# Post-LN decoder layer on one core: TensorE's two loops written out, tile 6's scores moved into the weighing, the attention result copied by PSUM banks, and two buffers for the first half of the keys

**Profiler page.** The page is one execution under the profiler, slowest core; times in us unless marked ns, Lnnn a source line. Parts: engine busy times, 40 slices in busy tenths (PEclk is TensorE's granted clock), DMA queues, the critical chain, the costliest instruction groups (busy, mean ns, idle before and its releaser), DMA issues. The chain is left out here.

```text
span 2069.9 us, 59303 instructions
## 1 busy us (share of the span) xinstructions
PE 1766.1 (85%) x24330; PEld 1281.1 (62%) x24331; DVE 1164.6 (56%) x2279; ACT 773.7 (37%) x1679; POOL 496.5 (24%) x652
## 2 busy tenths in 40 slices
PE   7988888889889888889888957999999815999997
PEld 5666666666566666666666645777677513667675
DVE  5665566566566566556566734766666531455553
ACT  4444444445444444444444521334334301122221
POOL 1111131111121111121111112443444243233332
PEclk8998999999899899889899988999999956999999
DMA  7423334233243242243242322111111074201110
GB/s 230 116 71 91 80 93 99 69 90 90 68 118 75 71 105 65 71 112 78 71 105 65 89 68 71 51 51 52 51 51 51 1 290 164 96 29 32 33 33 15
DMA packets 110287, 169.21 MB, mean 82 GB/s; under 512 B 15016, under 2 KB 75767, under 8 KB 109784
## 3 DMA queue, kind: packets, MB, share of 16 engines
q1 hardware_dynamic: 104472, 146.37, 26.0%
q0 software_dynamic: 5280, 13.80, 2.1%
q10 hardware_dynamic: 288, 5.24, 0.6%
HBM read 67.68 MB, written 31.49 MB: 48 GB/s over the span
## 5 line engine op out<-in xcount | busy, mean ns | idle before, releaser
L510 DVE TENSOR_REDUCE nmax<-S 128x1 f32<-128x640 f32 (+7 forms) x512 | 364.1, 753 | 329.4 <-PE S L335 322.3
L449 ACT ACTIVATE prob<-S,nmax 128x640 f32<-128x640 f32 (+7 forms) x512 | 375.7, 739 | 395.5 <-DVE nmax L510 395.5
L331 PE MATMUL S<-ks,qs 64*128 64x512 f32 (+3 forms) x1536 | 349.1, 567 | 47.0 <-ACT prob L449 46.0
L367 PE MATMUL O<-x2r,vrep 32*64 32x256 f32 (+4 forms) x8192 | 315.2, 296 | 55.1 <-issue 54.3
L367 PE MATMUL O<-turned,vrep 32*64 32x256 f32 (+4 forms) x8192 | 316.0, 296 | 8.4 <-issue 8.4
L367 PEld LDWEIGHTS O<-x2r,vrep 32*64 32x64 f32 x8192 | 269.2, 133 | 53.7 <-issue 35.5
L367 PEld LDWEIGHTS O<-turned,vrep 32*64 32x64 f32 x8192 | 268.9, 133 | 34.2 <-issue 34.2
L331 PEld LDWEIGHTS S<-ks,qs 64*128 64x128 f32 x1536 | 139.5, 203 | 174.9 <-issue 99.1
L525 DVE STREAM_TRANSPOSE x2r<-prob 128x512 f32<-128x512 f32 (+3 forms) x256 | 152.1, 594 | 151.6 <-PE O L367 151.6
L259 POOL TENSOR_TENSOR ob<-ob,xin 128x1024 f32<-128x1024 f32 x32 | 75.2, 2350 | 642.1 <-ACT ob L463 642.1
L313 PE MATMUL O<-ot,wh 128*128 128x512 f32 x512 | 180.9, 432 | 16.8 <-issue 16.8
(11 more groups left out here) (158 smaller groups left out, 2388.6 us busy)
## 6 DMA issues: line engine op xcount, KB each, us to landing
vrep<-v SPq DMA_DIRECT2D x512, 128.0 KB, 2.4
ot<-attention_t SPq DMA_DIRECT2D x8, 2048.0 KB, 8.1
w<-in_ffn_W SPq DMA_DIRECT2D x16, 1024.0 KB, 9.7
wraw<-in_attn_W_qkv SPq DMA_DIRECT2D x64, 192.0 KB, 3.1
attention_t<-ob SPq DMA_DIRECT2D x16, 512.0 KB, 2.7
attention_t<-ob SPq DMA_DIRECT2D x128, 64.0 KB, 1.7
sorted_rows<-zero SPq DMA_DIRECT2D x1, 5148.0 KB, 18.2
x2r<-sorted_rows POOLq DMA_DIRECT2D x39, 132.0 KB, 2.4
```

The source lines that it names most:

```text
L331: pe.matmul(S[h][:, at], qs[rows, t * P:(t + 1) * P], ks[rows, keys], start=True, stop=True)
L367: mm = pe.matmul(O[h * D:(h + 1) * D, a, cols], vrep[rows, par, q, k, h * D:(h + 1) * D], x[h][rows, at, k % 4, q, :], start=(k == 0 and q ...
L449: act.activation(prob[:, h, PROB_AT[t]:PROB_AT[t] + (t + 1) * P], S[h][:, base:base + (t + 1) * P], ACT.Exp, bias=nmax[:, t, h:h + 1], acc ...
L510: dve.tensor_reduce(nmax[:, t, h:h + 1], S[h][:, base:base + (t + 1) * P], AX.X, ALU.max, negate=True).then_inc(max_ready, 1)
```

**Timings so far.**

| | before |
|---|---|
| median of 3 runs | 2065.72 us (2055.31 to 2068.05) |
| profiled execution, its own time | 2071.54 us |
| its span | 2069.9 us |
| mean granted TensorE clock | 0.916 |
| TensorE matmuls busy | 1766.1 us (85%) |
| TensorE weight loads busy | 1281.1 us (62%) |
| VectorE busy | 1164.6 us (56%) |
| ScalarE busy | 773.7 us (37%) |
| instructions / of them TensorE's | 59303 / 24330 matmuls, 24331 loads |
| instruction queue q8 | 216 packets, 3.54 MB |

**Reference program.**

```python
def attn(inputs, W_qkv, W_out):                # B=4, L=1024, H=16, D=64
    q, k, v = jnp.split(inputs @ W_qkv, 3, axis=-1)   # then (b, l, H, D)
    score = jnp.einsum('bihd,bjhd->bijh', q, k) / D ** 0.5
    masked_score = score * mask + 1e+30 * (mask - 1.0)    # mask: lower triangle
    wmat = jax.nn.softmax(masked_score, axis=2)
    out = jnp.einsum('bijh,bjhd->bihd', wmat, v).reshape(b, l, H * D)
    return out @ W_out
x = _layernorm(x + attn(x, W_qkv, W_out))
x = _layernorm(x + cross_attention(x, ctx))
x = _layernorm(x + top1_experts(x))
```

**Modification.** In both TensorE programs the loop is replaced by a Python `for`, so that all 32 iterations and all 8 token groups are emitted in a row; the other engines keep their loops. In an iteration the scores of tile 6 are issued after tile 5 of the weighing instead of after tile 7. `expo` of tile 6 then waits for the turned tile 4, since both use the same columns of `prob`, and VectorE takes the row maxima of tile 6 ahead of turning tiles 4 and 5. `put` copies by pairs of banks (0 and 1, then 2 and 3) instead of by halves of the columns of all four; TensorE waits for the first copy only, projects Q0 and K0 of the next iteration into banks 1 and 0, then makes the scores of tile 7, then V0 and V1 behind the second copy. The first half of the keys has two buffers, by the parity of the iteration, so that K0's copy of n+1 can be made while tile 7 of n still reads its keys. ScalarE's copies follow the same order.

```diff
--- before.py
+++ after.py
@@ -58,7 +58,8 @@
         wl = sb("wl", [P, 2, KT, 2, P], F32R)
         qs = sb("qs", [P, L])
-        ks = sb("ks", [P, L])
+
+        ks = sb("ks", [P, 3, 512])
         v = sb("v", [P, LT, P])
@@ -84,7 +85,7 @@
         S = [ctx.enter_context(nc.psum_tensor(f"S{i}", [P, L], F32)) for i in range(2)]
         O = ctx.enter_context(nc.psum_tensor("O", [P, 4, 512], F32))
-        V0, Q0, K0, V1, K1, Q1 = range(6)
+        Q0, K0, V0, V1, K1, Q1 = range(6)
         BANK = {V0: 2, Q0: 1, K0: 0, V1: 3, K1: 0, Q1: 1}
         zero = sb("zero", [P, ROW])
@@ -117,6 +118,10 @@
         o_out = [sem("o_out0"), sem("o_out1")]
         block = ctx.enter_context(nc.Block())
+        def done(k, u):
+
+            return (V0, V1, Q0, K0).index(u) + 1 if isinstance(k, int) and k == 0 and u < K1 else 6 * k + u + 1
+
         wv = w_qkv.rearrange("(kt p) (three c) -> p kt three c", p=P, three=3)
         def wait(eng, signal, count):
@@ -314,7 +319,7 @@
                                        start=(m == 0), stop=(m == len(terms) - 1))
                 mm.then_inc(pr_ready, 1)
-            def scores(n, t):
+            def scores(n, par, t):
                 if t == 0:
                     pe.wait_ge(qk_ready, 4 * n + 2)
@@ -325,16 +330,18 @@
                 for c in range((width + 511) // 512):
                     n_cols = min(width - 512 * c, 512)
                     at = slice(base + 512 * c, base + 512 * c + n_cols)
-                    keys = slice(512 * c, 512 * c + n_cols)
+                    keys = slice(0, n_cols)
+                    part = par if c == 0 else 2
                     for h in range(2):
                         rows = slice(h * D, h * D + D)
-                        pe.matmul(S[h][:, at], qs[rows, t * P:(t + 1) * P], ks[rows, keys], start=True, stop=True)
-                for part in range(2):
+                        pe.matmul(S[h][:, at], qs[rows, t * P:(t + 1) * P], ks[rows, part, keys],
+                                  start=True, stop=True)
+                for m in range(2):
                     for h in range(2):
                         rows = slice(h * D, h * D + D)
-                        mm = pe.matmul(S[h][:, base + t * P:base + (t + 1) * P], identq[rows, part], maskq[rows, part],
+                        mm = pe.matmul(S[h][:, base + t * P:base + (t + 1) * P], identq[rows, m], maskq[rows, m],
                                        start=False, stop=True, skip_group_check=True)
-                        if part == 1:
+                        if m == 1:
                             mm.then_inc(s_ready, 1)
             def spread(n, par, last=False):
@@ -371,16 +378,16 @@
                 if tiles[-1] == LT - 1:
                     mm.then_inc(o_ready, 1)
-            for u in (V0, Q0, K0, V1):
+            for u in (V0, V1, Q0, K0):
                 if u == V0:
                     pe.wait_ge(w_in[0], 32)
                 if u in (V0, V1):
                     pe.wait_ge(x_in[u // V1], 16)
                 else:
-                    pe.wait_ge(split0, 1 + u)
+                    pe.wait_ge(split0, 2 + u)
                 project(0, 0, u)
-            scores(0, 0)
-            scores(0, 1)
+            scores(0, 0, 0)
+            scores(0, 0, 1)
             def iteration(n, par, first, last):
                 before = (lambda *tiles: None) if first else (lambda *tiles: weigh(n - 1, 1 - par, tiles))
@@ -390,8 +397,8 @@
                 if not first:
                     spread(n - 1, 1 - par)
                 project(n, par, Q1)
-                scores(n, 2)
-                scores(n, 3)
+                scores(n, par, 2)
+                scores(n, par, 3)
                 if not first:
                     pe.wait_ge(x_ready, 16 * n)
                     pe.wait_ge(v_in, 256 * n)
@@ -399,29 +406,34 @@
                     pe.wait_ge(qk_ready, 4 * n + 4)
                     pe.wait_ge(rb_ready, 2 * n)
                 before(0)
-                scores(n, 4)
+                scores(n, par, 4)
                 before(1, 2)
-                scores(n, 5)
-                before(3, 4, 5, 6, 7)
-                scores(n, 6)
+                scores(n, par, 5)
+                before(3, 4, 5)
+                scores(n, par, 6)
+                before(6, 7)
                 if not last:
                     if not first:
-                        pe.wait_ge(put_ready, 2 * n)
+                        pe.wait_ge(put_ready, 2 * n - 1)
                     else:
                         pe.wait_ge(qk_ready, 4)
-                        pe.wait_ge(v_ready, 2)
                     pe.wait_ge(split, 2 * n + 1)
-                    project(n + 1, 1 - par, V0)
                     project(n + 1, 1 - par, Q0)
-                scores(n, 7)
-                if not last:
                     pe.wait_ge(split, 2 * n + 2)
                     project(n + 1, 1 - par, K0)
+                scores(n, par, 7)
+                if not last:
+                    if first:
+                        pe.wait_ge(v_ready, 2)
+                    else:
+                        pe.wait_ge(put_ready, 2 * n)
+                    project(n + 1, 1 - par, V0)
                     project(n + 1, 1 - par, V1)
-                    scores(n + 1, 0)
-                    scores(n + 1, 1)
-
-            pairs(pe, iteration)
+                    scores(n + 1, 1 - par, 0)
+                    scores(n + 1, 1 - par, 1)
+
+            for n in range(NI):
+                iteration(n, n % 2, n == 0, n == NI - 1)
             spread(NI - 1, 1, True)
             pe.wait_ge(x_ready, 16 * NI)
             pe.wait_ge(rb_ready, 2 * NI)
@@ -429,23 +441,26 @@
         @block.scalar
         def _(act):
-            def keep(k, u):
-                act.wait_ge(pr_ready, 6 * k + u + 1)
-                cols = slice((u // K1) * 512, (u // K1 + 1) * 512)
-                act.activation((ks if u in (K0, K1) else qs)[:, cols], O[:, BANK[u]], ACT.Copy,
+            def keep(k, par, u):
+                act.wait_ge(pr_ready, done(k, u))
+                to = ks[:, par] if u == K0 else ks[:, 2] if u == K1 else qs[:, 0:512] if u == Q0 else qs[:, 512:1024]
+                act.activation(to, O[:, BANK[u]], ACT.Copy,
                                scale=1.0 if u in (K0, K1) else D ** -0.5).then_inc(qk_ready, 1)
             def values(k, u):
-                act.wait_ge(pr_ready, 6 * k + u + 1)
+                act.wait_ge(pr_ready, done(k, u))
                 wait(act, v_in, 256 * k)
                 act.activation(v[:, 4 * (u // V1):4 * (u // V1) + 4, :],
                                O[:, BANK[u]].rearrange("p (a c) -> p a c", c=P), ACT.Copy).then_inc(v_ready, 1)
-            def expo(n, t, heads=(0, 1)):
+            def expo(n, t):
                 base = (t % 2) * 512 if t < 4 else 0
-                for h in heads:
+                for h in range(2):
                     act.wait_ge(max_ready, 16 * n + 2 * t + h + 1)
+                    if t == 6:
+
+                        act.wait_ge(x_ready, 16 * n + 8 + h + 1)
                     act.activation(prob[:, h, PROB_AT[t]:PROB_AT[t] + (t + 1) * P], S[h][:, base:base + (t + 1) * P],
                                    ACT.Exp, bias=nmax[:, t, h:h + 1],
                                    accum_out=sums[:, t, h:h + 1]).then_inc(p_ready, 1)
@@ -460,8 +475,8 @@
             def put(n):
                 act.wait_ge(o_ready, n + 1)
                 for c in range(2):
-                    act.activation(ob[:, 4 * c:4 * c + 4].rearrange("p t (a j) -> p t a j", j=32),
-                                   O[:, :, c * P:(c + 1) * P].rearrange("p a (t j) -> p t a j", j=32),
+                    act.activation(ob[:, :, c * D:(c + 1) * D].rearrange("p t (a j) -> p t a j", j=32),
+                                   O[:, 2 * c:2 * c + 2, 0:256].rearrange("p a (t j) -> p t a j", j=32),
                                    ACT.Copy).then_inc(put_ready, 1)
             act.wait_ge(w_in[0], 32)
@@ -470,32 +485,30 @@
                 act.activation(wh[:, 0, :, qk, :], wraw[:, 0, :, qk, :], ACT.Copy).then_inc(high0, 1)
                 act.wait_ge(x_in[c], 16)
                 act.activation(xh[:, :, cols], xf[:, :, cols], ACT.Copy).then_inc(high0, 1)
-            for u in (V0, Q0, K0, V1):
+            for u in (V0, V1, Q0, K0):
                 if u in (V0, V1):
                     values(0, u)
                 else:
-                    keep(0, u)
+                    keep(0, 0, u)
             def iteration(n, par, first, last):
                 expo(n, 0)
                 if not first:
                     spread_copy(n - 1)
                 expo(n, 1)
-                keep(n, K1)
-                keep(n, Q1)
+                keep(n, par, K1)
+                keep(n, par, Q1)
                 for t in (2, 3, 4, 5):
                     expo(n, t)
                 if not first:
                     put(n - 1)
                 expo(n, 6)
                 if not last:
```

(34 more changed lines are left out.)

**Forecast.** The prediction took TensorE, idle nearly always for "issue", to bound self-attention. From 2066 us it took 105 for the loop turns and 75 for the new order inside iterations: 1886 us, 8 times in 10 between 1845 and 1930.

**Outcome.** Run time went down by 6.9%.

The changed kernel takes 1918.14 us (1913.17 to 1923.65, 4 runs) beside 2060.51 us for the kernel before: a ratio of 0.9314, 95% interval 0.9258 to 0.9369. The forecast was 1886 us, between 1845 and 1930: the time lies inside the range, 32 us above the forecast.

What follows compares the result with a forecast made beforehand.

Steps and rivals of the forecast that it cites:

- Instruction supply as the limit: Self-attention on TensorE: nearly all its idle time is for "issue", and short matmuls in the weighing use up instructions fastest.
- The loops written out: TensorE's iteration loop: 8.1 us lost at each of 13 turns, so writing it out should give 105 us.
- Tile 6's scores in the weighing: Near the weighing's last tiles: long matmuls there remove most of 1.65 us per stall and about 1 us of slow matmuls.
- the term of the order: Inside each iteration: shorter weighing stalls and score waits, less about 1 us of new waits; net 2.4 us x 32 = 75 us.
- The new wait for half of the copy: TensorE waits uncovered for half of the 1.09 us copy; with tile 6's exponentials waiting for turns, together about 1 us.
- The 0.76 us ahead of each first score: Wait before each iteration's first scores: most goes, as tile 6's maxima run under weighing and V0, V1 cover tile 7's exponentials.
- The rival that fell: TensorE's written-out code, fetched once: 2.06 us stalls at about 178 packets, about 2260 us; given little, any slower result 0.03.

**Why the prediction had the right direction, and two terms of the wrong size.**

**The main cause.** TensorE lost time waiting for its own instructions, and many of the matmuls behind such a wait ran at a low granted clock. In 30 iterations the stalls, waits of TensorE for which the profile shows no other engine ("issue"), fell from 110.0 us (52.0 behind the 13 jumps back of the loop, its turns, and 58.0 in the weighing) to 25.3 us, and the same 19,680 matmuls were busy for 922.9 us instead of 990.5 us, at a mean granted clock of 0.99 instead of 0.91. These two make 85 + 68 = 153 us; all other waits of TensorE cancel (33.6 us for exponentials before; 13.1 us for them and 20.8 us for the new copy after). The stretch lost 152 us. With the loops written out alone the kernel gained 60 us, with the new order alone 89 us, with both 142 us.

**Instruction supply as the limit: right.** The forecast read "issue" as missing instructions. Two things show it. With 128 instructions that do nothing put ahead of the unchanged code, the total of the stalls stayed (24.2 us beside 25.3 us), but all eleven iterations that had been without a stall now had one. A stall thus depends on where an instruction lies in the stream. And the places of the stalls form a grid. Counted in matmuls from an iteration's first scores, the changed kernel stalls at 456, 437 and 418 in iterations 6, 7 and 8, and at 451 and 579, then 432 and 560, then 413 in iterations 13, 14 and 15. Two stalls of one iteration are always 128 matmuls apart, which with their loads are 256 instructions, and the places come 19 matmuls earlier in each iteration. An iteration is 656 matmuls, as many loads and 6 instructions that wait, 1318 in all or 5 x 256 + 38, so the grid is one of 256 instructions; all 26 stalls lie on it within two instructions. In the kernel with the 128 instructions more, all stalls lie on the same grid, 128 instructions further on. The iterations without a stall follow it: their groups begin at 2, 10, 16, 24 and 29, 6.75 apart on average, and 256 / 38 is 6.7. The instruction queue moved 3.03 MB in 185 packets, 16.4 KB each.

The Trainium skill, page "Runtime: NRT & Kernel Launch", section "Instruction fetch mechanics", says that engines take their instructions in blocks of 16 KiB, 256 instructions each. The trace agrees, in the packet's size and in the grid of the stalls. The same section calls the crossing of a block's edge mostly hidden. The trace agrees for most edges (26 stalls at some 155 edges in 30 iterations of the changed kernel), but in the weighing of the kernel before 36 stalls took 58.0 us, and there the measurement decides.

The copies that spread the values, 2 MB an iteration on another queue, were not the reason: with them cut to an eighth, the stalls in the weighing of the kernel before were 58.1 us.

**The loops written out, 105 us forecast: the direction right, the term nearly twice too large.** Alone it gave 60 us, and on top of the new order 55 us. Two errors lie in it. The smaller: the forecast took 8.1 us a turn from one pair of iterations; over all 13 turns an iteration with a turn took 41.78 us and one without 34.56 us, 7.2 us apart, which makes 94 us. The larger: it held that an iteration of written-out code takes what an iteration without a turn took in the loop. It took more, 35.51 us instead of 34.56 us, because a turn also starts the stream anew at a fixed place. In the loop, the iterations met the edges of the grid at the same matmuls in every turn (a stall at matmul 528 in each even iteration from 4 to 28, at 505 in each odd one from 3 to 29) and had mostly one stall in the weighing (36 in 30 iterations); in written-out code the edge drifts and more than half of the iterations have two (47 in 30, 69.4 us instead of 58.0). That gave back 28 us. The kernel before held a sign of it. The forecast took the iterations that the kernel before has written out to be free of such cost, but iteration 1, written out ahead of the loop, had two stalls in the weighing, 3.40 us in all, and took 37.7 us.

The Trainium skill, same section, says that a taken branch breaks the sequential prefetch, and that the engine stalls for the target's block where that is not among the two at hand. The trace agrees with 52.0 us in 26 stalls behind 13 turns, and with 31 packets more on the instruction queue in each kernel that keeps the loops (216 instead of 185).

**Tile 6's scores in the weighing, most of the stall gone: right.** With the new order alone and the loop kept, the stalls in the weighing fell from 58.0 to 3.3 us and the kernel gained 89 us, more than the 75 us forecast (2.4 x 32 is 77; the forecast wrote 75). With the code written out, the new order took the stalls from 72.4 to 25.3 us and gained 85 us (2002.69 to 1918.14 us). The 25.3 us stay because the drifting edge still falls on the short matmuls in 19 of 30 iterations. An iteration takes 32.74 us there and 31.67 us where no turn falls in the looped version of the same order: 32 us given back in 30 iterations, much as the 28 us with the old order. So the term of the sum that missed is the loops': it was sized against the looped code of before, whose stalls stand still. It came out 45 us too high and the term of the order 14 us too low, so the two errors cancel in part; that the sum is off by only 32 us is to that extent luck.

**The place of that one call.** With tile 6's scores put back behind the weighing and all else as changed, the kernel took 2051.81 us, 134 us more. The stalls rose to 72.7 us, what they are in written-out code with the old order, so it is this place that removes them, and the waits for exponentials rose from 13.1 to 70.4 us. The forecast had both effects, but took the second for a part of 0.76 us an iteration. How much of the 134 us comes from VectorE and ScalarE still following the order made for the earlier place was not separated.

**The new wait for half of the copy: right.** Forecast at about 1 us an iteration together with the wait for tile 6's exponentials; measured 0.69 us (20.8 us in 30), and no wait ahead of tile 7's scores. The 0.76 us ahead of each first score went altogether, as forecast for most of it.

**The rival that fell.** Written-out code might have stalled at each of its blocks: stalls at about 178 of them would have made 2260 us. The changed kernel had 26 stalls in 30 iterations, some 155 blocks of instructions at 5.15 an iteration. Most of the edges cost nothing: 24 of the stalls came in weighing matmuls of at most 128 columns, and the other two in the first long matmuls right behind such a run.

**What stays open.** How far ahead the stream is fetched, and whether it is the latency of a block or the rate of the queue that is short, was not tried. Neither was a kernel that holds the edge at a harmless place, nor the copy by banks and the second key buffer each by itself.

**What to carry to other kernels.**

Where TensorE is idle for "issue" in a run of very short matmuls, suspect the supply of its instructions: count the instructions from stall to stall, or put some that do nothing ahead and see whether the stalls move. If they do, put a group of long matmuls that is ready anyway into that run, and look what other chain it starts earlier. Writing out a loop removes its turns (here 7.2 us each), but it also lets the edges of the instruction stream drift through the body, so size it by written-out iterations of the same trace, or take part of the gain off (here 28 of 94 us). Count a stall on TensorE with the slow matmuls behind it: here 85 us less idle time came with 68 us less of busy time.

**What the runs showed of the hardware that was not expected.**

- The stalls move when code is shifted by 128 instructions that do nothing: all eleven iterations without a stall got one, the total stayed (24.2 us and 25.3 us), and every stall moved to a place 128 instructions further on in a grid of 256.
- A wait on a semaphore that has long been met is not free on TensorE: 256 of them, as 128 instructions, moved the first scores of iteration 1 by 14.5 us, 0.11 us an instruction.
- A loop turn cost 7.2 us on average, of which 4.0 us are idle; cutting the copies that run beside it to an eighth left 3.7 us of idle time (47.9 us in 13 turns).
